# Start-up transfers of an attention and expert kernel: issue queue, order of loads, pad copies, and 79 tiles for 80

## The diff under test

The eight transfers of ones into the keys are issued by ScalarE's queue in step -1. Key slot 1 is zeroed by VectorE as its first instruction, and the loads of slots 1 to 3 wait for their own zeroing. `load_max` is split in two: the store of the maxima stays first, the load of the next keys comes after it, and the load of the maxima last. In step 1 only the first expert's 128 pad rows are stored; the other 15 copies are made from DRAM to DRAM in step 16. The number of tiles is 79, no longer rounded up to a multiple of 16.

```diff
-TILES = -(-((B * D * TOPK - E) // P + E) // LT) * LT
-LAST = TILES - LT
+TILES = (B * D * TOPK - E) // P + E
+LAST = (TILES - 1) // LT * LT
@@ sync: load_split
                 if b == 0:
                     sp.wait_ge(fill_done, 1)
+                elif b < QSLOTS:
+                    sp.wait_ge(zero_done, b)
@@ sync
-            def load_max(b):
-                s, q = b % 2, b % QSLOTS
+            def stage_max(b):
+                s = b % 2
                 if b >= 2:
                     sp.wait_ge(m_loaded[(b - 2) % QSLOTS], 16 * ((b - 2) // QSLOTS + 1))
                 sp.wait_ge(nmh_ready, b + 1)
                 sp.wait_ge(nml_ready, b + 1)
                 for i in range(2):
                     sp.dma_start(mstage[s, :, i], nmt[:, i, :].bitcast(F32)).then_inc(mstaged[s], 16)
+
+            def load_max(b):
+                s, q = b % 2, b % QSLOTS
                 sp.wait_ge(mstaged[s], 32 * (b // 2 + 1))
@@ sync: steps
                 if live(t - 1):
-                    load_max(t - 1)
+                    stage_max(t - 1)
                 if live(t + 1):
                     load_split(t + 1)
+                if live(t - 1):
+                    load_max(t - 1)
                 if live(t + 2):
                     stage_split(t + 2)
                 if t + 4 >= 3 and live(t + 4):
                     load_ctx(t + 4)
-                if t == -1:
-                    sp.wait_ge(fill_done, 3)
-                    sp.wait_ge(zero_done, 3)
-                    for q in range(0, QSLOTS, 2):
-                        for j in range(HJ):
-                            key_ones(q, j)
                 if t == 1:
                     sp.wait_ge(pad_ready, 1)
-                    sp.dma_start(xs.rearrange("(e c) r -> c e r", e=E)[0:P], rows[:, 0, 0:1, :].to_broadcast([P, E, ROW]))\
-                        .then_inc(pad_stored, 16)
+                    sp.dma_start(xs[0:P], rows[:, 0, 0, :]).then_inc(pad_stored, 16)
+                if t == B:
+                    sp.wait_ge(pad_stored, 16)
+                    sp.dma_start(xs.rearrange("(e c) r -> c e r", e=E)[0:P, 1:E], xs[0:P].unsqueeze(1).to_broadcast([P, E - 1, ROW]))\
+                        .then_inc(pads_stored, 16)
@@ sync, ahead of the tiles
+            sp.wait_ge(pads_stored, 16)
@@ scalar: steps
+                    if p == 4 and t == -1:
+                        act.wait_ge(fill_done, 3)
+                        act.wait_ge(zero_done, 3)
+                        for q in range(0, QSLOTS, 2):
+                            for j in range(HJ):
+                                key_ones(q, j)
@@ vector
+            zero_keys(1)
             for t in STEPS:
...
                     if p == 3 and t == -2:
-                        zero_keys(1)
                         set_up()
```

More of the change, by code:

```diff
@@ L277, in build @@
         pad_stored = sem("pad_stored")
+        pads_stored = sem("pads_stored")
         xt_loaded = [sem(f"xt_loaded{i}") for i in range(TS)]
@@ L394, in _ @@
                 load_ctx(b)
[L396 to L401, removed]
             for t in STEPS:
@@ L451, in _ @@
             for k in range(TS):
-                sp.wait_ge(y_stored[k], uses(TILES))
+                sp.wait_ge(y_stored[k], 16 * -(-(TILES - k) // TS))
             def load_choices(b, k):
@@ L551, in _, with key_ones @@
             act.dma_start(wb_sb[:, 2 * N:], wb[:, 2 * N:]).then_inc(wb_loaded, 16)
+            ones = pt[0:2, 0:2].rearrange("p s j n -> p (s j) n")
+            def key_ones(q, j):
+                r = QK + 2 * j
+                act.dma_start(kbd[r:r + 2, q:q + 2, :, j, :].rearrange("p q g n -> p (q g) n").bitcast(F32), ones)\
+                    .then_inc(keyones, 16)
             def take_ab(b, i):
```

## What the kernel has to compute

```python
B, D, N, H, HD, E, TOPK, HID = 16, 128, 256, 16, 8, 16, 4, 176
# per batch element b: x[b] and ctx[b] are D x N
q = rotary(Wq @ layernorm(x) + bq);  k = rotary(Wk @ ctx + bk);  v = Wv @ ctx + bv
prob = softmax(q.T @ k / sqrt(HD))              # per head, N x N
x = x + Wm @ (v @ prob.T) + bm
# then, per token (a row of N), top 4 of 16 experts, gates from sigmoid(gate_w @ xn) + gate_b
xn = layernorm(x)
x = x + silu(xn @ w1s) * (xn @ w3s) @ w2s                          # shared
      + sum_k weight_k * (silu((xn @ w1[e_k]) * (xn @ w3[e_k])) @ w2[e_k])   # routed
```

## Where the time went without the edit

| what | value |
|---|---|
| time, median of 3 (lowest to highest) | 629.63 us (628.82 to 632.55) |
| profiled execution: its own time, its span | 627.6 us, 625.7 us |
| TensorE busy in the span, granted clock | 86%, 0.94 of full speed |
| TensorE busy in 42 to 52, 52 to 70, 70 to 92, 92 to 112 us | 7.8, 12.3, 14.2, 19.7 us |
| VectorE's memset of key slot 1 (L1053) | starts at 10.14 us, 3.47 us |
| GpSimd's next addition L484 of the same size | starts at 15.70 us, 0.72 us |
| expert tiles | 80 |

### Profiler output for the unedited kernel

How to read it: one execution, slowest core, us unless ns; L and a number is a source line. 1 busy time by engine, 2 the same in 40 slices (tenths; PEclk the granted TensorE clock), 3 DMA queues, 4 the chain that set the end, 5 groups by cost and what they waited for, 6 DMA issues and landing times.

```text
span 625.7 us, 14228 instructions
## 1 busy us (share of the span) xinstructions
PE 536.7 (86%) x3712; PEld 411.4 (66%) x3712; DVE 465.6 (74%) x1302; ACT 342.6 (55%) x905; POOL 272.3 (44%) x299
## 2 busy tenths in 40 slices
PE   4387759999999999999999998889999999999500
PEld 3254536776676766776676665679888998899400
DVE  4477436788878787788778887868877887788477
ACT  2201426666666657665756677658766666666200
POOL 7633203364476446654533334514444444444400
PEclk9679789999999999999999999799999999999855
DMA  4334654354454534444343115434444444441197
GB/s 148 109 113 116 181 158 131 98 169 134 127 160 130 159 114 144 147 143 115 119 138 92 40 38 213 158 82 127 127 123 125 120 123 116 110 117 63 43 362 267
DMA packets 70241, 82.89 MB, mean 132 GB/s; under 512 B 18712, under 2 KB 60959, under 8 KB 70176
## 3 DMA queue, kind: packets, MB, share of 16 engines
q1 hardware_dynamic: 59988, 61.33, 33.6%
q0 software_dynamic: 6912, 16.86, 7.6%
q10 hardware_dynamic: 3276, 3.89, 1.8%
HBM read 47.75 MB, written 36.26 MB: 134 GB/s over the span
## 4 chain that ended last, share of the span: by engine, by line
PE 66%; DVE 9%; SPq 9%; DMA 8%; issue 4%; POOL 2%; ACT 1%; ACTq 0%; DVEq 0%; POOLq 0%
PE t_ps L1006 12%; PE o_ps L803 10%; PE m_ps L1030 8%; PE s_ps L779 7%; PE t_ps L790 7%; PE s_ps L991 4%; DVE nm L1088 4%; PE o_ps L1018 3%; PE m_ps L861 3%; PE m_ps L827 2%; PE m_ps L899 2%; PE m_ps L766 2%; SPq L376 2%; DMA out<-yo 2%; DMA mstage<-nmt 2%
## 5 line engine op out<-in xcount | busy, mean ns | idle before, releaser
L1088 DVE TENSOR_REDUCE nm<-s_ps 128x2 f32<-128x512 f32 x256 | 171.2, 682 | 69.1 <-PE s_ps L779 68.9
L591 ACT ACTIVATE pt<-t_ps 128x512 f32<-128x512 f32 x256 | 139.0, 596 | 90.4 <-PE t_ps L790 89.6
L779 PE MATMUL s_ps<-kbd,qs 96*128 96x512 f32 x256 | 111.3, 496 | 23.5 <-DMA kbd<-stage 15.5
L543 POOL DMA_INDIRECT ys<-ysb,meta x80 | 78.7, 984 | 107.0 <-DVE ysb L1414 73.7
L790 PE MATMUL t_ps<-qs,kbd 104*128 104x256 f32 x512 | 87.4, 292 | 0.5 <-ACT pt L591 0.5
L790 PEld LDWEIGHTS t_ps<-qs,kbd 104*128 104x128 f32 x512 | 79.1, 192 | 11.2 <-ACT pt L591 2.3
L779 PEld LDWEIGHTS s_ps<-kbd,qs 96*128 96x128 f32 x256 | 47.6, 196 | 47.5 <-DVE nm L1088 20.7
L1006 PE MATMUL t_ps<-w_hi,xtt 128*128 x320 | 78.6, 327 | 0.0
L511 POOL DMA_INDIRECT xs<-rows,slotu x60 | 60.7, 1011 | 22.1 <-issue 18.1
L475 POOL TENSOR_SCALAR rstd<-mv 128x1 f32<-128x1 f32 x32 | 7.4, 230 | 143.9 <-DVE mv L1130 88.1
L803 PE MATMUL o_ps<-pt,vt 128*32 128x256 f32 x1024 | 69.4, 389 | 0.0
(11 more groups left out here) (173 smaller groups left out, 1029.7 us busy)
## 6 DMA issues: line engine op xcount, KB each, us to landing
stage<-hl SPq DMA_DIRECT2D x93, 128.0 KB
xt<-xs SPq DMA_DIRECT2D x80, 128.0 KB, 2.1
yg<-ys SPq DMA_DIRECT2D x16, 512.0 KB, 5.2
qs<-stage SPq DMA_DIRECT2D x16, 384.0 KB
kbd<-stage SPq DMA_DIRECT2D x64, 96.0 KB
w_lo<-w SPq DMA_DIRECT2D x16, 352.0 KB
w_lo<-w SPq DMA_DIRECT2D x4, 1024.0 KB, 11.3
xs<-rows SPq DMA_DIRECT2D x1, 2064.0 KB, 13.2
```

Source lines behind the costliest of these rows:

```text
L543: pool.indirect_dma_start(ys, bass.IndirectOffsetOnAxis(ap=meta[:, i % LT, 1:2].bitcast(U32), axis=0), ysb[:, i % TS, :], None, bounds_che ...
L591: act.activation(pt[:, pair % PSLOTS, 2 * hh:2 * hh + 2, :].rearrange("p j n -> p (j n)"), t_ps[hh][:, :], ACT.Exp, scale=SCALE).then_inc( ...
L779: mm = pe.matmul(s_ps[hh][:, :], qs[0:QK, b % QSLOTS, g, c * P:(c + 1) * P], kbd[0:QK, b % QSLOTS, g, 2 * hh:2 * hh + 2, :].rearrange("p j ...
L1088: dve.tensor_reduce(nm[:, b % 2, at:at + HG * NC + 1:HG * NC], s_ps[hh][:, :].rearrange("p (j n) -> p j n", j=2), AX.X, ALU.max, negate=Tr ...
```

## Expected

TensorE was taken to bound nearly every step from about 92 us, starved for keys before that by SyncE's order. Gains of 10 + 1.7 + 2.1, about 14 us, took 629.6 to 616 us, range 612 to 620.5.

## Timing with the edit

The kernel now needs 2.8% less time.

The changed kernel took 611.33 us (610.75 to 613.23, three runs) against 629.63 us: ratio 0.9717, 95% interval 0.9668 to 0.9765, or 18 us with an interval of about 15 to 21.

The account below looks back on a forecast made before the run.

Parts of the forecast that it names:

- counting a removed wait by its idle time alone: TensorE's waits before steps 1 to 3: at most the 13.5 us of idleness can go, 9.5 to 11 counted.
- the staging of the keys is the limit: Key loads: staged keys land some 7.8 us after their issue, which becomes the new limit on the waits' fall.
- The memset, counted by half: Start: without slot 1's memset beside GpSimd's 4.26 us addition, first keys staged up to 3.5 us earlier; half counted, 1.7.
- The cost that was feared at the start: Start: the moved memset runs beside GpSimd's own memset, whose end the first norm waits for; no separate size given.
- The ones, counted among what leaves the path: SyncE's queue: the ones took 6.71 us of it and leave the path of the keys; no separate gain given.
- One tile less, 2.07 us: Tiles: one tile less saves one period, 2.07 us.
- The late pad copy should hide: Late pad copy: has until about 406 us and should hide; if it crawls, 20 us or more, about 636 us.
- 10 + 1.7 + 2.1: Whole kernel: 10 us from the waits, 1.7 from the memset, 2.1 from one tile less, about 14 us.

Follow-up runs that it names:

- the longer fillers: The kernel before with 13 and 26 idle-time matmuls ahead of the first scores of steps 2 and 3, no transfer moved: 633.27 us, ratio 1.0060.

## Afterwards

### Why the gain was larger than predicted

The direction was right: 616 us, 612.0 to 620.5, was forecast, and 611.33 us was measured, 0.7 us below the range and 4.5 us below its centre. One of the three executions, with 613.23 us, lies inside the range.

**Main cause.** The keys of steps 2 and 3 now arrive before TensorE needs them. It had stood idle for 4.2 and 7.6 us there, and both waits are gone, 11.8 us in all. Two parts of the change are needed for that. With the pads stored early again TensorE waited 8.0 us before step 3 and the kernel took 619.93 us (ratio 0.984). With the maxima's load ahead of the keys' again it waited 2.8 us before step 2 and 1.8 before step 3, and the kernel took 620.72 us (ratio 0.983). The whole change has 0.972, so either one undone costs 7 to 9 us of the 18. The two costs can't be added, since they lengthen the same waits.

**The step that failed: counting a removed wait by its idle time alone.** The prediction said that the waits can only fall by what TensorE stood idle, 13.5 us, of which 9.5 to 11 would go, and its sum put nothing beside this for the clock. The waits before steps 1 to 3 did fall by 9.7 us net, as forecast. But a wait also had a price behind it. After the waits of 4.2 and 7.6 us the profile shows TensorE at a granted clock of 0.50, its lower level of 1.2 GHz, and the matmuls are back at full speed only some 6 and 5 us after the first scores. Steps 2 and 3 were 1.8 and 2.0 us longer for it than they are now. With matmuls whose results nothing reads put into these waits of the kernel before, and no transfer moved, the clock stayed at 1.00 and step 3 took 19.82 us in place of 21.81. In step 1 of the changed kernel the same happened the other way: behind the wait of 3.8 us the clock fell, behind the 1.7 us of the kernel before it had not, and the step is 1.9 us longer. The clock's term, missing from the sum, was thus 3.8 us gained and 1.9 lost, 1.9 net. The Trainium skill, "TensorE: Matmul & The Clock Gate", Part 1, has it that "the default state is throttled, and activity releases the throttle"; the traces of both kernels agree, with 0.50 behind each of these waits of 3.8 us or more and 1.00 later in the step.

That the wait of 1.7 us before step 1 cost nothing in the kernel before was luck. In other executions the clock fell behind waits of 1.76, 1.78, 2.2 and 2.8 us, at once or within about 1.5 us after TensorE had begun again; behind waits of 1.67 and 1.99 us, and behind all of 1.2 us or less, it didn't.

**Where the remaining waits fell.** The split of the 9.7 us was other than told: 11.8 us fell before steps 2 and 3, and 2.1 came back before step 1. There the staging of the keys is the limit, as the prediction feared: it was asked for last at 32.3 us and had landed by 41.3, 9.0 us later, where the prediction had counted 7.8.

**The memset, counted by half.** The prediction gave the earlier zeroing of slot 1 a gain of 1.7 us out of 3.5, since the cause wasn't sure. The first scores began 3.0 us sooner, so this term was 1.3 us too small. With the memset moved back alone, the addition beside it took 4.26 us again, the first scores came 3.4 us later and the kernel took 616.59 us. The cost that was feared at the start, a slower memset on GpSimd, didn't appear: it took 3.51 us with VectorE's beside it, as without. A smaller cost may have: VectorE's first instruction for the norm now starts behind its own memset, at 5.02 us in place of 3.36, and the addition started at 10.56 in place of 10.00. How much of this 0.56 us comes from loads that landed at another moment stays open.

**The ones, counted among what leaves the path.** Eight issues left SyncE's queue, but on ScalarE's queue they took 10.84 us in place of 6.71 and ran beside the staging of the next keys, whose issues took 7.3 us in place of 4.2. With the ones put back on SyncE alone, the wait before step 1 was 2.2 us in place of 3.8, but step 0 took 15.1 us in place of 14.3 and short waits came back before steps 2 and 3, so that the stretch from the first scores to step 4 took 69.30 us against 69.17. Step 0 is the one part that gained, 0.9 us, and the prediction didn't name it. On the whole this part shows no gain in the traces. The kernel with the ones put back took 615.23 us, 3.9 more than the changed one, and its profiled execution lost 4.6 us outside what was moved, by a first load that came later and a last scatter that landed later. Whether its other executions did too isn't known, so a gain of a few microseconds by the move isn't ruled out.

**One tile less, 2.07 us.** Close: the mean period is 2.17 us, and the experts' stretch fell by 2.33 us.

**The late pad copy should hide.** It did. SyncE issued it at 343.67 us, it held up no later issue (the next is the load of w2 at 365.10), and the first matmul of the experts kept the gain of the start: 15.1 us against 15.4 at step 4.

The sum had 10 + 1.7 + 2.1 = 13.8 us. The traces show 9.7 (waits) + 3.0 (first scores) + 1.9 (clock) + 0.9 (step 0) + 2.3 (tile) = 17.8, less 1.0 lost between step 4 and the end, which is the 16.8 us between the spans. With the clock's 1.9 us alone added, the forecast would have been 614; with the memset's missing 1.3 us as well, 612.6. The medians are 18.3 us apart, 1.5 more than the two profiled executions, and no trace shows where these 1.5 us are; the executions of one kernel differ by more.

### What to carry to other kernels

Price a wait of TensorE by its length and by the clock behind it: look at the granted clock and at the duration of the matmuls in the 5 us or so behind the wait, not at the first pair only, since here the clock fell as late as about 1.5 us after work had begun again. Where they are longer than the same matmuls elsewhere (1.2 us against 0.7 for the scores here), removing the wait gives back their excess as well, here 1.8 to 2.0 us for each of the two waits that went. A wait of 2 us can cost this too, and the same wait can cost it in one execution and not in another. In a queue that issues in program order, put what the critical engine needs next ahead of a load that must wait for its own store, and move large stores with small rows away from steps in which short transfers are due. Work moved to another queue isn't free: here the moved issues took longer, so did the other queue's issues beside them, and the engine that issued them did its own work later.

### What the hardware showed that was not expected

- The memset beside GpSimd's addition lengthens it in one place and not in another. At 19.24 us in the changed kernel VectorE's same memset (3.47 us) ran beside GpSimd's multiplication and the next addition, which kept their 1.26 and 1.27 us. Where the addition took 4.26 us, in four of four executions, the memset had a cast from float32 to bf16 right behind it, and the addition ended after both. The Trainium skill, "SBUF — State Buffer", section "Who interferes with whom", names casts among the operations that can take the pair of ports which the two engines share, and hold it for a whole instruction. That the two do stand in each other's way is seen in the changed kernel: there the same cast ran beside GpSimd's multiplication, which had started 0.11 us earlier, and took 0.75 us in place of 0.16. That the waiting cast claims the ports while the memset still runs fits the rows but was not tried.
- Issuing is slower when two queues issue small transfers at once: the last two stores of the staging took SyncE 4.30 us beside ScalarE's ones and 1.94 without them. The eight ones took 10.84 us on ScalarE's queue and 6.71 on SyncE's, where nothing ran beside them; how much of this is the overlap and how much the other engine wasn't separated.
- The last scatter of rows before the experts landed in 2.4 to 3.1 us in five of the eight profiled executions and in 5.6 to 5.7 us in the other three (the maxima loaded first, the ones on SyncE's queue, the longer fillers). It lies on the chain that ends last, so it makes about 3 us of difference between two executions. None of the three edits touches this transfer or its step, so it seems to have nothing to do with them, but no kernel was profiled in both forms.
